# A GNN's last node stage: batches of four written out instead of a loop over batches of seven

## What was changed

The stage takes its 98 tiles in 24 batches of four and one of two, all written out, with constant addresses. The gathers read their indices straight from `last`, with one semaphore for each of eight row buffers, and each waits for the tile that was eight before it to be turned. TensorE turns tiles as they land and projects batch b - 1 after the second tile of batch b. `turned` has two buffers of one bank each, as `product` has; statistics, roots and shifts have two buffers. SyncE loads the own part of batch b + 2 and then stores batch b. The loop helpers and the norm helpers are deleted.

```diff
...
-def gather_last_rows(pool, s, last, table, staged, rows, copied, begun, landed, used, b, k, u):
-
-    reach(pool, used[k], u)
-    pool.tensor_copy(staged[:, k, :], last[:, bass.ds(b * BATCH, BATCH)]).then_inc(copied, 1)
-    pool.wait_ge(copied, b + 1)
-    pool.sem_inc(begun, 1)
-    for t in range(BATCH):
-        pool.indirect_dma_start(rows[:, k, t, :], None, table,
-                                bass.IndirectOffsetOnAxis(staged[:, k, t:t + 1], 0)).then_inc(landed[k], 16)
...
 def nodes_after_layer1(nc, s, mem, out):
 
 
...
+    D, W = s.d, 4
+    batches = batches_of(s, W, (2,))
     with phase(nc) as (ctx, semaphore):
...
         def sem(name):
             return semaphore("after_" + name)
 
         def sb(name, shape, dt=F32):
             return ctx.enter_context(nc.sbuf_tensor("after_" + name, shape, dt))
 
...
+        rows_turned, rowsT_ready, product_ready, combined, measured, moments_made, rooted, inverted, shifted = (
+            sem(x) for x in ("rows_turned", "rowsT_ready", "product_ready", "combined", "measured", "moments_made",
+                             "rooted", "inverted", "shifted"))
+        normalised, weighed, summed, finished = (sem(x) for x in ("normalised", "weighed", "summed", "finished"))
+        landed = [sem(f"landed{t}") for t in range(2 * W)]
+        own_landed, stored = ([sem(f"{x}{k}") for k in range(2)] for x in ("own_landed", "stored"))
+        rows = sb("rows", [P, 2 * W, D])
+        rowsT, own, update, normal, result = (
+            sb(x, [P, 2, W, D]) for x in ("rowsT", "own", "update", "normal", "result"))
+        statistics, moments = sb("statistics", [P, 2, W, 6]), sb("moments", [P, 2, W, 2])
+        root, inverse, shift = (sb(x, [P, 2, W]) for x in ("root", "inverse", "shift"))
+        turned = [ctx.enter_context(nc.psum_tensor(f"after_turned{k}", [P, W, P], F32)) for k in range(2)]
+        product = [ctx.enter_context(nc.psum_tensor(f"after_product{k}", [P, W, D], F32)) for k in range(2)]
         block = ctx.enter_context(nc.Block())
...
+        last = len(batches) - 1
 
         @block.gpsimd
         def _(pool):
...
+            for tile in range(s.tiles):
+                t = tile % (2 * W)
+                reach(pool, rows_turned, tile - 2 * W + 1)
+                pool.indirect_dma_start(rows[:, t, :], None, mem.result_dram,
+                                        bass.IndirectOffsetOnAxis(mem.last[BY_DST][:, tile:tile + 1], 0)
+                                        ).then_inc(landed[t], 16)
 
         @block.tensor
         def _(pe):
...
+            def project(b, size):
+                k = b % 2
                 pe.wait_ge(rowsT_ready, b + 1)
...
+                reach(pe, combined, batches[b - 1][0] if b >= 2 else 0)
+                for t in range(size):
                     mm = pe.matmul(product[k][:, t, :], rowsT[:, k, t, :], mem.wu_mean[:], start=True, stop=True)
                 mm.then_inc(product_ready, 1)
...
+
+            for b, (first, size) in enumerate(batches):
+                reach(pe, rowsT_ready, b - 1)
+                for tile in range(first, first + size):
+                    pe.wait_ge(landed[tile % (2 * W)], (tile // (2 * W) + 1) * 16)
+                    pe.transpose(turned[b % 2][:, tile - first, :], rows[:, tile % (2 * W), :], mem.ident
+                                 ).then_inc(rows_turned, 1)
+                    if tile == first + 1 and b:
+                        project(b - 1, batches[b - 1][1])
+            project(last, batches[last][1])
 
         @block.scalar
         def _(act):
...
+            def normalise(b, size):
+                k = b % 2
+                act.wait_ge(moments_made, batches[b][0] + size)
+                act.activation(root[:, k, 0:size], moments[:, k, 0:size, 1], ACT.Sqrt, bias=mem.eps[:, 0:1]
+                               ).then_inc(rooted, 1)
+                act.wait_ge(shifted, b + 1)
+                reach(act, finished, b - 1)
+                for t in range(size):
                     act.activation(normal[:, k, t, :], update[:, k, t, :], ACT.Identity,
...
+                                   bias=shift[:, k, t:t + 1], scale=inverse[:, k, t:t + 1]).then_inc(normalised, 1)
+
+            for b, (first, size) in enumerate(batches):
+                act.wait_ge(rows_turned, first + size)
+                reach(act, product_ready, b - 1)
+                act.copy(rowsT[:, b % 2, 0:size], turned[b % 2][:, 0:size]).then_inc(rowsT_ready, 1)
+                if b:
+                    normalise(b - 1, batches[b - 1][1])
+            normalise(last, batches[last][1])
 
         @block.vector
         def _(dve):
...
+            def finish(b):
+                k, (first, size) = b % 2, batches[b]
+                at = slice(first * D, (first + size) * D)
+                dve.wait_ge(normalised, first + size)
+                some = normal[:, k, 0:size]
+                dve.tensor_tensor(some, some, mem.gamma[:].unsqueeze(1).to_broadcast([P, size, D]), ALU.mult
+                                  ).then_inc(weighed, 1)
+                flat = some.rearrange("p t d -> p (t d)")
                 dve.wait_ge(weighed, b + 1)
...
+                dve.tensor_tensor(flat, flat, mem.h_beta[:, at], ALU.add).then_inc(summed, 1)
                 dve.wait_ge(summed, b + 1)
...
+                reach(dve, stored[k], b // 2 * 16)
+                dve.scalar_tensor_tensor(result[:, k, 0:size].rearrange("p t d -> p (t d)"), flat, 0.0, mem.x[:, at],
                                          ALU.max, ALU.add).then_inc(finished, 1)
 
...
+            for b, (first, size) in enumerate(batches):
+                k = b % 2
+                dve.wait_ge(own_landed[k], (b // 2 + 1) * 16)
                 dve.wait_ge(product_ready, b + 1)
...
+                for t in range(size):
                     dve.scalar_tensor_tensor(update[:, k, t, :], product[k][:, t, :],
...
+                                             mem.scale[:, first + t:first + t + 1], own[:, k, t, :],
                                              ALU.mult, ALU.add).then_inc(combined, 1)
...
+                for t in range(size):
+                    dve.wait_ge(combined, first + t + 1)
+                    dve.bn_stats(statistics[:, k, t, :], update[:, k, t, :]).then_inc(measured, 1)
+                dve.wait_ge(measured, first + size)
+                for t in range(size):
+                    dve.bn_aggr(moments[:, k, t, :], statistics[:, k, t, :]).then_inc(moments_made, 1)
+                if b:
+                    finish(b - 1)
+                dve.wait_ge(rooted, b + 1)
+                dve.reciprocal(inverse[:, k, 0:size], root[:, k, 0:size]).then_inc(inverted, 1)
+                dve.wait_ge(inverted, b + 1)
+                dve.scalar_tensor_tensor(shift[:, k, 0:size], moments[:, k, 0:size, 0], -1.0, inverse[:, k, 0:size],
+                                         ALU.mult, ALU.mult).then_inc(shifted, 1)
+            finish(last)
 
         @block.sync
         def _(sp):
...
+            def load(b):
+                k, (first, size) = b % 2, batches[b]
+                reach(sp, combined, batches[b - 1][0] if b >= 2 else 0)
+                sp.dma_start(own[:, k, 0:size].rearrange("p t d -> p (t d)"),
+                             mem.own_dram[:, first * D:(first + size) * D]).then_inc(own_landed[k], 16)
+
+            def store(b):
+                k, (first, size) = b % 2, batches[b]
                 sp.wait_ge(finished, b + 1)
...
+                full = min(size, s.nodes // P - first)
+                sp.dma_start(out[first * P:(first + full) * P, :].rearrange("(t p) d -> p t d", p=P),
+                             result[:, k, 0:full]).then_inc(stored[k], 16)
+                if full < size:
+                    sp.dma_start(out[(first + full) * P:s.nodes, :], result[0:s.nodes % P, k, full, :]
+                                 ).then_inc(stored[k], 16)
+
+            load(0)
+            load(1)
+            for b in range(last + 1):
+                if b + 2 <= last:
+                    load(b + 2)
+                store(b)
+            for k in range(2):
+                sp.wait_ge(stored[k], ((last + 2 - k) // 2 + (last % 2 == k)) * 16)
 
 
 def gnn_kernel(nc, x, src, dst, edge_attr, fc_w, fc_b, w_layer0, w_msg, b_msg, w_upd, b_upd, gamma, beta, out):
```

More of the change, by code:

```diff
@@ L1393, in _ @@
             dve.tensor_copy(mem.final[BY_DST][:], total[:, s.tail - 1, J - 1, :])
[L1396 to L1415, removed]
@@ L1418, in make_norm @@
[L1418 to L1430, removed]
@@ L1433, in measure_rows @@
-def measure_rows(norm, dve, b, tile):
-    dve.sem_inc(norm.passed, 1)
-    for t in range(BATCH):
[L1437 to L1446, removed]
@@ L1673, in nodes_after_layer1 @@
 def nodes_after_layer1(nc, s, mem, out):
-    D = s.d
+    D, W = s.d, 4
+    batches = batches_of(s, W, (2,))
     with phase(nc) as (ctx, semaphore):
-        norm = make_norm(nc, ctx, semaphore, mem, "norm_u")
         def sem(name):
```

(72 more changed lines are left out.)

## What the kernel has to compute

```python
summed = segment_sum(msg, dst, n)
counts = segment_sum(ones, dst, n)
mean_msg = summed / maximum(counts, 1.0)[:, None]
h = concatenate([x, mean_msg], axis=-1) @ W_upd + b_upd
mu = mean(h, axis=-1); var = mean(square(h - mu), axis=-1)
h = (h - mu) * rsqrt(var + 1e-5) * gamma + beta
return relu(h + x)
```

## Baseline

| What | us |
|---|---|
| median of 3 runs (4664.96 to 4669.58) | 4665.4 |
| the profiled execution: its time, its span | 4666.76, 4665.0 |
| last stage: first own part issued | 4499.68 |
| last gather begins | 4636.94 |
| last pass of VectorE (`result`) begins, 1.09 long | 4659.74 |
| last store issued | 4661.28 |
| whole kernel busy: PE, DVE, ACT, POOL | 3402.1, 2639.9, 1226.8, 3319.0 |

### One profiled run, no edit

How to read it: one execution, slowest core, us unless ns; L and a number is a source line. 1 busy time by engine, 2 the same in 40 slices (tenths; PEclk the granted TensorE clock), 3 DMA queues, 4 the chain that set the end, 5 groups by cost and what they waited for, 6 DMA issues and landing times. The chain is left out here.

```text
span 4665.0 us, 59907 instructions
## 1 busy us (share of the span) xinstructions
PE 3402.1 (73%) x14248; PEld 2059.9 (44%) x14248; DVE 2639.9 (57%) x6097; ACT 1226.8 (26%) x3291; POOL 3319.0 (71%) x3465
## 2 busy tenths in 40 slices
PE   1288888888998999999676666666666666666644
PEld 0144444444444444444565444444444444444433
DVE  8788888787666666666564333333333333333337
ACT  7211111111222222222464222222222222222223
POOL 0277777777777777776675777777777777777765
PEclk9999999999999999999898888888888888888865
DMA  4177777776777777777685555555555555555533
GB/s 128 55 254 254 264 255 264 258 268 249 267 261 260 264 265 263 266 260 262 199 246 175 161 156 158 154 160 158 158 156 156 158 158 158 159 157 155 160 106 120
DMA packets 369286, 931.37 MB, mean 200 GB/s; under 512 B 82719, under 2 KB 148935, under 8 KB 319081
## 3 DMA queue, kind: packets, MB, share of 16 engines
q1 hardware_dynamic: 191032, 561.69, 33.1%
q0 software_dynamic: 119296, 264.20, 21.0%
q10 hardware_dynamic: 58800, 103.64, 6.6%
HBM read 389.92 MB, written 539.28 MB: 199 GB/s over the span
## 5 line engine op out<-in xcount | busy, mean ns | idle before, releaser
L1008 POOL DMA_INDIRECT e_rows<-h_dram,index x1564 | 1521.7, 973 | 666.9 <-issue 476.4
L911 POOL DMA_INDIRECT e_rows<-message_dram,e_staged x1564 | 1476.8, 944 | 505.0 <-issue 442.0
L1057 DVE SCALAR_TENSOR_TENSOR e_best<-e_best,mask,e_z 128x512 f32<-128x512 f32 x1564 | 1168.6, 747 | 518.1 <-PE e_z L1093 419.2
L1093 PE MATMUL e_z<-fc_w,e_hT 128*128 128x512 f32 x3128 | 1436.5, 601 | 0.2 <-DVE e_best L1057 0.2
L1318 PE MATMUL e_z<-e_rows,ident_wide 128*128 128x512 f32 x782 | 534.0, 771 | 522.5 <-DMA e_rows<-message_dram,e_staged 522.0
L1093 PEld LDWEIGHTS e_z<-fc_w,e_hT 128*128 128x128 f32 x3128 | 571.4, 194 | 558.1 <-issue 475.5
L1378 DVE SCALAR_TENSOR_TENSOR e_total<-e_total,mask,e_message 128x128 f32<-128x128 f32 x1564 | 542.3, 347 | 271.6 <-ACT e_message L1348 99.2
L1129 ACT COPY e_hT<-e_turned 128x512 f32<-128x512 f32 x391 | 228.9, 585 | 1669.3 <-PE e_turned L1085 1647.6
L904 DVE COPY e_staged<-index 128x4 int32 (+1 forms) x392 | 75.0, 192 | 985.6 <-PE e_z L1321 983.8
L1321 PEld LDWEIGHTS e_z<-wm_attr,e_attrT 128*128 128x128 f32 x3128 | 498.4, 227 | 251.2 <-issue 251.2
L1348 ACT ACTIVATE e_message<-e_z 128x512 f32<-128x512 f32 x391 | 227.6, 582 | 1060.5 <-PE e_z L1321 1058.6
(11 more groups left out here) (182 smaller groups left out, 2414.4 us busy)
## 6 DMA issues: line engine op xcount, KB each, us to landing
best_dram<-e_best SPq DMA_DIRECT2D x391, 1024.0 KB
result_dram<-e_total ACTq DMA_DIRECT2D x391, 256.0 KB
e_attr<-in_edge_attr_dram SPq DMA_DIRECT2D x391, 224.0 KB
e_rows<-h_dram,index POOLq DMA_INDIRECT x1564
e_rows<-message_dram,e_staged POOLq DMA_INDIRECT x1564
e_attr<-in_edge_attr_dram SPq DMA_DIRECT2D x391, 30.0 KB
h_dram<-h SPq DMA_DIRECT2D x14, 448.0 KB, 3.0
after_own<-own_dram SPq DMA_DIRECT2D x14, 448.0 KB
```

Source lines behind the costliest of these rows:

```text
L911: pool.indirect_dma_start(rows[:, ch, j, :], None, table, bass.IndirectOffsetOnAxis(staged[:, ch, j:j + 1], 0)).then_inc(landed[ch], 16)
L1008: pool.indirect_dma_start(rows[:, ch, j, :], None, mem.h_dram, bass.IndirectOffsetOnAxis(mem.index[edges.n][:, c + j:c + j + 1], 0)).then_ ...
L1057: dve.scalar_tensor_tensor(best[:, ch, j, :], state, mem.mask[edges.n][:, c + j:c + j + 1], z[j][:], ALU.add, ALU.max).then_inc(scanned, 1)
L1093: pe.matmul(z[j][:], hT[:, k, j, :], mem.fc_w[:], start=True, stop=True).then_inc(z_ready[j], 1)
```

## Measured

The kernel needs nearly the same time, 0.35% less.

The kernel took 4649.5 us (median of 8 runs, 4646.6 to 4653.2) against 4665.2 us before (8 runs beside it): a ratio of 0.9965 with a 95% interval of 0.9955 to 0.9975, 15.7 us less. The profiled execution has a span of 4646.2 us, 18.8 less than the one shown of before. Some of that is chance, as the median's gain is 15.7: in the traces of this document the stage's first own part is issued anywhere from 4494.8 to 4504.4 us, though nothing ahead of it was changed.

The account below looks back on a forecast made before the run. GpSimd's gathers were taken to bound the last stage. Gathers ending about 10 us earlier and about 12 us less behind them made 22, to about 4643; 4 given back to VectorE left 4647 us, range 4640 to 4656.

Parts of the forecast that it names:

- The gathers set the pace, and the 9.2 us of index copies in their row go: Last stage, GpSimd: gathers limit it; removing 13 index copies with waits, 0.71 us each, saves 9.2 us.
- The 6 us of slow gathers that were to stay: Last stage, GpSimd: some 6 us from gathers running slower during VectorE's wide passes, expected to remain.
- About 1 us ahead of the first gather: Entry of the last stage: about 1 us expected to go ahead of GpSimd's first gather.
- VectorE becomes the limit and gives 4 us back: Last stage: VectorE's 5.1 us round per batch of four slightly exceeds the gathers' 5.0, giving back 4 us.
- the 0.6 us counted for waits: VectorE's round on four tiles: some 0.6 us of waits, each about 0.15, within the 5.1 us round.
- ScalarE's loop: Last stage: ScalarE copies batch b + 1 only after normalising batch b - 1, about 9.7 us for two batches.
- The part behind the last gather shrinks by 12 us: End of the last stage: the 27.1 us shrinks by about 12, with two tiles left instead of seven.
- The strongest way to the slow side: VectorE's rounds take 6.1 us from fixed costs, adding some 24 us, about 4669; slower by over 0.2%: chance 0.05.

## Afterwards

### Why the total came out right and two of its terms did not

The main cause of the measured 15.7 us is that GpSimd issues its 98 gathers of the last stage in an unbroken row; the second is that less work is left when the last one ends. In the traces the gathers took 137.1 us before and 126.4 after, and what stands behind the last fell from 27.1 to 20.3. The first part was got by itself: with the loop written out and only the indices read straight from the table, in batches of seven as before, the kernel took 4658.1 us against 4666.4, with gathers of 124.8 us and 27.7 behind them. So was the second: with the whole change but batches of seven the kernel took 4653.8 with 25.0 us behind the last gather, with batches of four 4649.5 and 20.3 (the intervals of the two times overlap, the traces tell them apart). Of the 6.8 us behind the last gather 4.7 are thus the size of the batch; the other 2.1 came with the rest of the rewriting and were not taken apart.

**The gathers set the pace, and the 9.2 us of index copies in their row go: held, but the price was put on the wrong instruction.** The prediction read 0.71 us for the copy of the indices and its wait, after every seventh gather. Put back into the changed kernel without the semaphore increment that followed the wait, a copy cost 0.17 us. Leaving out that increment alone, in the kernel before with its loop written out, took the gathers from 134.6 to 127.5 us and the kernel to 4659.9 us. Of 13 x 0.71 us, about 7.0 came with the increment, whose own record in the trace is 17 ns, and 2.2 with the copy. For this change the sum is the same, as both were deleted. The Trainium skill's page Perfetto Trace Analysis, section Summary: the profiler window per engine type, says that for an instruction of the sequencer alone, as this increment is in the trace, the profiler reports only its execution, while the waiting for semaphores and the time until their change arrives stay hidden; the trace agrees as far as 17 ns are on record and 0.54 us of each gap could be assigned only by an edit, but what fills the 0.54 is not shown. The 6 us of slow gathers that were to stay came down to some 4.3 (96.8 us busy, of which 98 gathers at 0.944 are 92.5), which is the other 1.6 of the 10.7 us.

**About 1 us ahead of the first gather: over-sized.** The first gather began 1.2 us earlier, but 0.8 of that lay ahead of the stage. GpSimd's idle time at the stage's entry, where it waits for the other engines, grew from 2.40 to 3.07 us, so the first copy's removal brought about 0.4: the first gather itself starts 0.8 us behind the last semaphore instruction of the entry, where the copy had started after 0.1.

**VectorE becomes the limit and gives 4 us back: this did not happen.** Its round on four tiles was put at 5.1 us, against 5.0 for four gathers. Even by these figures 24 rounds would cost 2.4 us, so the 4 had no sum behind it. The round measured 4.6, because the 0.6 us counted for waits is a few hundredths a gap in the new code. The gaps ahead of the `h_beta` and `result` passes were 0.24 and 0.32 us in the median in the kernel before, 0.15 and 0.18 with its loop written out, and 0.03 to 0.04 in the change, which also has no separate increments on VectorE; that these are the rest was not tried there. VectorE waits 32.4 us in the stage for products, and the gathers take the same time in batches of four (126.4 us) as of seven (127.2). ScalarE's loop, put at 9.7 us for two batches, held nothing back either: every gap between gathers stayed at 0.30.

**The part behind the last gather shrinks by 12 us: it shrank by 6.8.** This is the step that failed furthest. The prediction scaled every engine's work to the two tiles that are left and took the batch of four before them to be finished alongside. But TensorE projects a batch only behind the second tile of the next one, which at the end is the very last tile. So VectorE came free at 4629.94, waited 2.2 us, and had two whole rounds to go, of about 4.6 and 4.2 us. With the last four projected ahead of the two last tiles that part fell to 18.1 us. That is still 3 above the predicted 15, and there too the round of 4.6 on the four stands ahead of the two's; no run took it away. The last tile also landed late, 5.0 us after its gather's start instead of 2.7. It landed as late in the kernel with the early product, where VectorE didn't wait for it; by estimate the 2.2 us needed both the order and the late landing.

The two misses, 4 us not given back and 5 us not gained, nearly cancel. It is by this luck, and not by each term, that the time of 4649.5 us lies near the predicted 4647 and inside the range. The strongest way to the slow side, rounds of 6.1 us on VectorE, was far from the 4.6 that was measured.

### What to carry to other kernels

In a stage that one engine's issue limits, look at every instruction between two of its long ones, also those that the timeline leaves out or shows with a few nanoseconds: leave one out and look at the gap. Smaller batches shorten what is left when the last input lands, but only if the work before them is already done; check which product or copy is ordered behind the last arrival. Before calling another engine the next limit, take its gaps from straight code of the same kind, as waits counted from looped code put 0.5 us too much into a round here.

### What the runs showed of the hardware

- A separate semaphore increment on GpSimd, between its wait for its own copy and an indirect DMA, cost 0.54 us: the gap is 0.81 us with it and 0.27 without, in the same place. The increment itself is on record with 17 ns. At the entry of the changed stage a gather also starts 0.8 us behind a semaphore instruction of 17 ns, where the copy before started 0.1 us behind one. Why an indirect DMA starts so late there is open.
- An indirect DMA of 128 rows keeps GpSimd 0.94 us, but 25 of 98 before and 23 of 98 after took more than 1.0 us, up to 1.79. All 48 overlap one of VectorE's three wide passes, which read two arrays in SBUF, and 48 of the other 148 gathers overlap one too without being slowed that far. The Trainium skill's GPSIMD Engine Reference, section 1 (Specifications), says that GpSimd's interfaces to SBUF are shared with VectorE and contend with its instructions that have two SBUF inputs; the trace agrees as far as the slow ones go. In the four kernels that take batches of seven with the loop written out just 5 to 8 of 98 were slow, with copies of the indices or without, and what decides which pass disturbs a gather was not tried.
- The last gather of the changed kernel landed late, with SyncE's transfers just behind it. It began at 4624.79, and a store of 256 KB and the load of an own part were issued 0.34 and 0.78 us later:

```profile
4625.13 0.39 SPq L1730 DMA_DIRECT2D out_dram<-after_result  x1
4625.57 0.50 SPq L1723 DMA_DIRECT2D after_own<-own_dram  x1
```

It landed 5.0 us after its start, where the median of the 36 landings on record in the stage is 2.6. Of these 36, the 19 with a transfer of SyncE issued within 2 us of their start have a median of 3.4 us, the other 17 of 2.5; in the kernel before it is 2.7 for 23 and 2.6 for 75. So the transfers alone don't settle it, and no run took them away.
